# Routing of the tokens batch by batch inside cross-attention, with a fixed region of 13 tiles for each expert

### Which function is being tuned?

```python
x = x + self_attention(layernorm(x), wq, wk, wv, wo)
x = x + cross_attention(layernorm(x), context, Wq, bq, Wk, bk, Wv, bv, Wo, bo)
def ffn(x):                       # called with layernorm(x); its result is added to x
    feats = x.reshape(-1, d)      # 3200 x 256
    eid = argmax(feats @ centroids.T, axis=1)
    xhat = (feats - mu) * rsqrt(var + EPS)
    for e in range(8):
        h = xhat * gamma[e] + beta[e]
        y = feats + relu(h @ w1[e] + b1[e]) @ w2[e] + b2[e]     # 256 -> 1024 -> 256
        alpha = sigmoid(feats @ centroids[e])
        out = out + (eid == e) * (alpha * y + (1 - alpha) * feats)
```

### What does the change do?

The routing stage is gone. Its work is done in cross-attention's steps: in the step of batch b, GpSimd computes the features of b - 2, TensorE transposes those of b - 3, computes the affinities of b - 4 and the places of b - 5 within their experts (a product with a triangular matrix for this batch, one with the running counts), VectorE chooses the expert of b - 4, and GpSimd turns places into slots and sends the rows of b - 5. As the totals aren't known then, each expert has a fixed region of 13 tiles (the most that it can get), and a table of 20 entries, made after the last batch, says where each tile's rows lie. The rows that hold empty slots grow to 26,880 and are written in seven pieces, one after each group of values in self-attention, where they had been written at once at the start. The steps of the first six batches, instead of two, stand outside the loop. The tables of the experts are loaded in cross-attention's block, and the weights of the first two tiles are asked for at its end.

```diff
@@ -42,7 +43,9 @@
 NF = F // 128
 T = 256
 TILES = (B * S + E * (T - 1)) // T
-SLOTS = TILES * T
+MAXT = (B * S + T - 1) // T
+REGION = MAXT * T
+SLOTS = E * REGION + T
 ROWW = D + 1
...
-        AHEAD = {ROUNDS + 1: (FQ, FQ + 1), ROUNDS + 2: (FQ + 2, FQ + 3)}
+        AHEAD = {ROUNDS + 1: (FQ,), ROUNDS + 2: (FQ + 1, FQ + 2, FQ + 3)}
...
-            sp.wait_ge(x_loaded, 16 * (QUADS - 2))
-            sp.dma_start(xs.rearrange("(k p) d -> p k d", p=128),
-                         c.empty[:].unsqueeze(1).to_broadcast([128, SLOTS // 128, ROWW])).then_inc(c.xs_cleared, 16)
+            PIECE = SLOTS // (QUADS - 1)
+
+            def clear(n):
+
+                sp.dma_start(xs.rearrange("(n k p) d -> n p k d", n=QUADS - 1, p=128)[bass.ds(n, 1)].rearrange(
+                    "o p k d -> p (o k) d"), c.empty[:].unsqueeze(1).to_broadcast([128, PIECE // 128, ROWW])
+                             ).then_inc(c.xs_cleared, 16)
+
             def values_through(q):
...
                 values_through(q)
+                clear(q - 1)
...
-        K0, Q0, K1, MT1, V0, MT0, V1, V2, XT = range(9)
...
+        K0, Q0, K1, MT1, RT, V0, MT0, V1, V2, XT = range(10)
         KEYS = (K0, K1)
-        FILLS = 9
+        FILLS = 10
         PACKS = 5
+
+        def chosen(b):
+
+            if not isinstance(b, int):
+                return b - 3, b - 4, b - 5
+            return tuple(n if 0 <= n < B else None for n in (b - 3, b - 4, b - 5))
...
+            if f == RT:
+                return b - 3
...
+            for dst, src in ((c.gam, moe["gamma"]), (c.bet, moe["beta"]), (c.b1_sb, moe["b1"])):
+                sp.dma_start(dst[:], src).then_inc(c.tables, 16)
+            for dst, src in ((c.cen, moe["centroids"]), (c.b2_sb, moe["b2"])):
+                sp.dma_start(dst[:], src.rearrange("(o e) d -> o e d", o=1).to_broadcast([128, E, D])
+                             ).then_inc(c.tables, 16)
+            sp.wait_ge(c.tiles_ready, 2)
+            for j in range(2):
+                load_weights(sp, c, expert_of(sp, c, j), j, moe["w1"], moe["w2"])
...
+            def normalised_features(n):
+
+                pool.wait_ge(r_mv_ready, n + 1)
+                pool.sem_inc(pool_passed, 1)
+                pool.tensor_scalar(r_var[:], r_mv[:, 1:2], EPS, None, ALU.add).then_inc(r_eps_added, 1)
+                pool.wait_ge(r_eps_added, n + 1)
+                pool.tensor_tensor(r_rstd[:], r_var[:], c.minus_half[0:S, 0:1], ALU.pow).then_inc(r_rstd_ready, 1)
+                pool.tensor_copy(row_in[:], at_batch(c.x, n, slice(0, D))).then_inc(row_ready, 1)
+                pool.wait_ge(r_rstd_ready, n + 1)
+                pool.wait_ge(row_ready, n + 1)
+                reach(pool, r_filled, n)
+                pool.sem_inc(pool_passed, 1)
+                pool.tensor_scalar(feats[:], row_in[:], r_mv[:, 0:1], r_rstd[:], ALU.subtract,
+                                   ALU.mult).then_inc(feats_ready, 1)
+
+            def add_counts(n, p):
+
+                pool.wait_ge(onehot_ready, n + 1)
+                pool.tensor_tensor(counts[:, 1 - p], counts[:, p].bitcast(F32), onehot[:, p].bitcast(F32),
+                                   ALU.add).then_inc(counts_ready, 1)
+
+            def send_rows(n, p):
+
+                pool.wait_ge(r_copied, n + 3)
+                reach(pool, routed[p], (n - p) * 8)
+                pool.sem_inc(pool_passed, 1)
+                pool.tensor_copy(row_out[:, p], at_batch(c.x, n, slice(0, ROWW))).then_inc(row_copied, 1)
+                pool.tensor_tensor(place[:, 0], found[:, 1 - p, 1], region[:], ALU.add).then_inc(placing, 1)
+                pool.wait_ge(placing, n * 5 + 1)
+                pool.tensor_tensor(place[:, 1], place[:, 0], onehot[:, p].bitcast(F32), ALU.mult).then_inc(placing, 1)
+                pool.wait_ge(placing, n * 5 + 2)
+                pool.tensor_tensor(place_4[:], place[:, 1, 0:4], place[:, 1, 4:8], ALU.add).then_inc(placing, 1)
+                pool.wait_ge(placing, n * 5 + 3)
+                pool.tensor_tensor(place_2[:], place_4[:, 0:2], place_4[:, 2:4], ALU.add).then_inc(placing, 1)
+                pool.wait_ge(placing, n * 5 + 4)
+                pool.tensor_tensor(slot_f[:], place_2[:, 0:1], place_2[:, 1:2], ALU.add).then_inc(placing, 1)
+                pool.wait_ge(placing, n * 5 + 5)
+                pool.sem_inc(pool_passed, 1)
+                pool.tensor_copy(slot[:, p:p + 1], slot_f[:]).then_inc(slot_ready, 1)
+                pool.wait_ge(slot_ready, n + 1)
+                pool.wait_ge(row_copied, n + 1)
+                if isinstance(n, int) and n == 0:
+                    pool.wait_ge(c.xs_cleared, 16 * (QUADS - 1))
+                pool.sem_inc(pool_passed, 1)
+                pool.indirect_dma_start(out=xs, out_offset=bass.IndirectOffsetOnAxis(ap=slot[:, p:p + 1], axis=0),
+                                        in_=row_out[:, p], in_offset=None).then_inc(routed[p], 16)
+
+            def routing(b, p):
+
+                if not isinstance(b, int) or 0 <= b - 2 < B:
+                    normalised_features(b - 2)
+                _, found_now, placed_now = chosen(b)
+                if found_now is not None:
+                    add_counts(found_now, p)
+                if placed_now is not None:
+                    send_rows(placed_now, 1 - p)
...
+                routing(b, p)
 
             over_batches(pool, step)
+            for b in range(B, B + 5):
+                routing(b, b % 2)
+            for p in range(2):
+                pool.wait_ge(routed[p], 16 * (B // 2))
...
+            def routing(b, p):
+
+                turned_now, found_now, placed_now = chosen(b)
+                src = bank(p, RT)
+                act.wait_ge(r_filled, fill_of(b, RT) + 1)
+                if turned_now is not None:
+                    ins = act.copy(f_t[:], src[:, 2 * E:2 * E + KD * S])
+                parts = slice(0 if found_now is not None or b == B + 4 else 1, 2 if placed_now is not None else 1)
+                if parts.start < parts.stop:
+                    ins = act.copy(found[:, p, parts], src[0:S, E * parts.start:E * parts.stop].rearrange(
+                        "p (n e) -> p n e", e=E))
+                ins.then_inc(r_copied, 1)
...
                 exps(b, 1, 2)
+                if exists(b, RT):
+                    routing(b, p)
                 exps(b, 2, 0)
...
-            def route_stats(b):
-                dve.wait_ge(x2_ready, b + 1)
-                stats = (c.route_stats[:, b] if isinstance(b, int)
-                         else c.route_stats[:, bass.ds(b, 1), :].rearrange("p b s -> p (b s)"))
-                dve.bn_stats(stats, at_batch(c.x, b, slice(0, D)))
+            def route_stats(n):
+                dve.wait_ge(x2_ready, n + 1)
+                reach(dve, r_mv_ready, n)
+                dve.sem_inc(dve_passed, 1)
+                dve.bn_stats(r_stats[:], at_batch(c.x, n, slice(0, D))).then_inc(r_stats_ready, 1)
+
+            def route_moments(n):
+                dve.wait_ge(r_stats_ready, n + 1)
+                reach(dve, feats_ready, n)
+                dve.sem_inc(dve_passed, 1)
+                dve.bn_aggr(r_mv[:], r_stats[:]).then_inc(r_mv_ready, 1)
+
+            def choose(n, p, part):
+
+                if part > 0:
+                    dve.wait_ge(choice, n * 4 + part)
+                if part == 0:
+                    dve.wait_ge(r_copied, n + 2)
+                    dve.reduce_max(top[:, 0:1], found[:, p, 0], AX_X).then_inc(choice, 1)
+                elif part == 1:
+                    dve.scalar_tensor_tensor(out=best[:, 0], in0=found[:, p, 0], scalar=top[:, 0:1], in1=first_w[:],
+                                             op0=ALU.is_ge, op1=ALU.mult).then_inc(choice, 1)
+                elif part == 2:
+                    dve.tensor_tensor(best[:, 1], best[:, 0], nan_w[:], ALU.add).then_inc(choice, 1)
+                elif part == 3:
+                    dve.reduce_max(top[:, 1:2], best[:, 1], AX_X).then_inc(choice, 1)
+                else:
+                    reach(dve, slot_ready, n - 1)
+                    dve.sem_inc(dve_passed, 1)
+                    dve.tensor_scalar(onehot[:, p], best[:, 1], top[:, 1:2], None, ALU.is_equal
+                                      ).then_inc(onehot_ready, 1)
+
+            def tiles():
+
+                n = [0]
+
+                def link(ins):
+                    n[0] += 1
+                    ins.then_inc(table, 1)
+                    dve.wait_ge(table, n[0])
+
+                dve.wait_ge(r_copied, B + 2)
+                total = found[0:1, (B + 4) % 2, 0]
+                link(dve.tensor_tensor(full, total.unsqueeze(2).to_broadcast([1, E, MAXT]),
+                                       steps[:].unsqueeze(1).to_broadcast([1, E, MAXT]), ALU.is_gt))
+                link(dve.tensor_reduce(n_tiles, full, AX_X, ALU.add))
+                end, step, j = n_tiles, 1, 0
+                while step < E:
+                    dst = ends[j % 2]
```

(196 more changed lines are left out.)

204 lines of the change are left out of this document (7 added, 197 removed).

### What does the profiler show before the change?

How to read it: one execution, slowest core, us unless ns; L and a number is a source line. 1 busy time by engine, 2 the same in 40 slices (tenths; PEclk the granted TensorE clock), 3 DMA queues, 4 the chain that set the end, 5 groups by cost and what they waited for, 6 DMA issues and landing times. The chain is left out here.

```text
span 1634.5 us, 39265 instructions
## 1 busy us (share of the span) xinstructions
PE 1444.6 (88%) x12244; PEld 1249.5 (76%) x12244; DVE 963.9 (59%) x2371; ACT 758.2 (46%) x1830; POOL 557.3 (34%) x690
## 2 busy tenths in 40 slices
PE   4899899999999999599999999999977029999997
PEld 3688878888787878578888888888867028888886
DVE  5647474756666655367777777777752225555553
ACT  4547474646555565146555555555541002222221
POOL 5244343525252616322222222222201443333332
PEclk9999999999999999689999999999995559999999
DMA  5813030303021211377676667676621514555551
GB/s 183 238 25 82 1 80 0 80 10 70 22 59 30 50 41 43 98 200 187 190 185 189 186 189 188 186 191 184 177 58 49 151 53 157 178 173 189 183 184 52
DMA packets 160098, 195.82 MB, mean 120 GB/s; under 512 B 83742, under 2 KB 128453, under 8 KB 159782
## 3 DMA queue, kind: packets, MB, share of 16 engines
q1 hardware_dynamic: 154504, 186.19, 41.5%
q0 software_dynamic: 3968, 6.59, 1.3%
q10 hardware_dynamic: 1568, 2.30, 0.5%
HBM read 138.67 MB, written 58.11 MB: 120 GB/s over the span
## 5 line engine op out<-in xcount | busy, mean ns | idle before, releaser
L1244 DVE TENSOR_REDUCE row_max<-psb_s 100x1 f32<-100x361 f32 x512 | 263.4, 531 | 140.3 <-PE psb_s L1387 134.4
L1136 ACT ACTIVATE probs<-psb_t 121x400 f32<-121x400 f32 (+1 forms) x384 | 190.3, 507 | 114.7 <-PE psb_t L1397 112.0
L1387 PE MATMUL psb_s<-k,q 97*100 97x362 f32 x512 | 185.4, 364 | 15.4 <-DVE row_max L1244 9.5
L510 POOL TENSOR_TENSOR diag<-neg_ident,row_max 100x400 fp32r<-100x400 f32 x128 | 112.0, 896 | 184.3 <-DVE row_max L603 153.9
L1397 PE MATMUL psb_t<-q,k 98*121 98x200 f32 (+1 forms) x768 | 147.1, 274 | 2.1 <-ACT probs L1136 1.7
L2079 PE MATMUL psd_y<-w_sb,hid 128*128 128x256 f32 x640 | 144.5, 379 | 0.0
L2071 PE MATMUL psd_h<-h_in,w_sb 128*128 128x256 f32 x640 | 143.0, 382 | 1.4 <-ACT h_in L1937 1.4
L2071 PEld LDWEIGHTS psd_h<-h_in,w_sb 128*128 128x128 f32 x640 | 122.6, 192 | 18.6 <-issue 1.8
L2079 PEld LDWEIGHTS psd_y<-w_sb,hid 128*128 128x128 f32 x640 | 120.1, 190 | 15.5
L1397 PEld LDWEIGHTS psb_t<-q,k 98*121 98x121 f32 (+1 forms) x768 | 125.4, 184 | 6.2 <-ACT probs L1136 2.7
L1387 PEld LDWEIGHTS psb_s<-k,q 97*100 97x100 f32 x512 | 86.0, 168 | 41.4 <-DVE row_max L1244 27.4
(11 more groups left out here) (226 smaller groups left out, 3596.1 us busy)
## 6 DMA issues: line engine op xcount, KB each, us to landing
w_sb<-in_w SPq DMA_DIRECT2D x40, 1024.0 KB, 7.7
packed_keys<-k_st SPq DMA_DIRECT2D x32, 724.0 KB, 3.6
k<-packed_keys SPq DMA_DIRECT2D x64, 362.0 KB
v_rows<-v_tok SPq DMA_DIRECT2D x32, 400.0 KB
v_ext<-v_rows SPq DMA_DIRECT2D x32, 400.0 KB
q<-packed_queries SPq DMA_DIRECT2D x64, 200.0 KB
k<-packed_keys SPq DMA_DIRECT2D x64, 181.0 KB
packed_queries<-q_st SPq DMA_DIRECT2D x128, 50.0 KB, 2.6
```

What stands on the lines that cost most here:

```text
L510: pool.tensor_tensor(diag[:, g % 2], c.neg_ident[0:S, 0:S].unsqueeze(1).to_broadcast([S, GH, S]), row_max[:, g // 2 % 2, g % 2].unsqueeze( ...
L1136: act.activation(probs[0:KT[kt], u % 2, kt], ps_t[i % 2][0:KT[kt], 0:4 * S], ACT.Exp, scale=HD2 ** -0.5).then_inc(probs_ready, 1)
L1244: dve.reduce_max(row_max[:, p, h:h + 1], ps_s[h % 2][0:S, 0:S2], AX_X).then_inc(max_ready, 1)
L1387: pe.matmul(ps_s[h % 2][0:S, 0:S2E], q2[0:97, p, u, g, S * a:S * (a + 1)], k2[0:97, p, u, g], start=True, stop=True).then_inc(scores_ready, 1)
```

### How long did it take before?

| | before |
|---|---|
| median of 3 runs | 1639.34 us (1637.56 to 1639.75) |
| profiled execution | 1636.23 us, span 1634.5 us |
| TensorE busy | 1444.6 us (88%) |
| VectorE busy | 963.9 us (59%) |
| ScalarE busy | 758.2 us (46%) |
| GpSimd busy | 557.3 us (34%) |
| DMA | 195.82 MB, 120 GB/s over the span |
| w_sb<-in_w, 40 transfers | 1024.0 KB each, 7.7 us from issue to landing (median) |
| routed_rows<-empty, 1 transfer | 5140.0 KB, 20.1 us |
| granted TensorE clock | 1.00 from 705 to 1186 us, 0.50 from 1245 to 1270 us |

### Faster or slower?

The edit saved 4.5% of the run time.

The kernel after takes 1565.61 us (median of 4 runs, 1563.73 to 1566.67) where the one before takes 1638.45 us beside it (1637.54 to 1639.75): a ratio of 0.9554, 95% interval 0.9537 to 0.957.

What follows compares the result with a forecast made beforehand. TensorE was taken to set the pace in cross-attention (busy 471.29 of 481.00 us), so work added there is paid in full. Sum: 1639.3 - 73 (routing stage) + 25 (loop) - 1 (clearing) = 1590 us, range 1571 to 1612.

Steps and rivals of the forecast that it cites:

- 36 us left and 73 saved: Last residual to first expert tile's statistics: some 36 us instead of 108.8 with the routing stage removed, 73 us saved.
- 12 us from the residual to the request for the weights: Tail for the last batch after cross-attention: statistics to counts, about 17 linked small operations for tile tables, estimated 12 us.
- 21 us for 4 MB of weights: Before the first expert tile: four 1024 KB transfers in a row take 21 us, first load of rows behind them.
- 3 us for the moved clearing: Start of self-attention: the single clearing ahead of the first values becomes seven pieces on idle queues, 3 us given back.
- 0.7 us a batch on TensorE and 3 us for VectorE: Cross-attention loop: added TensorE products cost 22 us for 32 batches, VectorE's extra steps between the maxima 3 us more.
- The last piece of the clearing before the key bias's store: The clearing's last piece stands before the key bias's store: 2 us lost.
- The strongest way to the other side: Cross-attention: new fills make TensorE wait for GpSimd, VectorE, ScalarE, 2.5 us each batch; about 1650 us; slower given 0.04.

### Why was the prediction wrong: faster was right, two terms of the sum were not?

- The main cause of the gain was named rightly. Routing batch by batch under cross-attention shortens the stretch from the last residual to the first expert tile's statistics from 108.8 to 37.3 us. These 71.5 us are the whole gain (70.2 us between the two traces, 72.8 by the medians); what the change cost in cross-attention and what it gave in self-attention nearly cancel. The prediction had 36 us left and 73 saved. With only the sends put back behind the last batch that stretch took 65.5 us, so 28.2 us come from sending early and 43.3 from computing early.
- That those 36 us came out so close is luck: two errors cancel. It put 12 us from the residual to the request for the weights, and it was 22.2 (1221.54 to 1243.78 us). GpSimd works off the last batches one after the other: from one send of rows to the next it is 7.0 us where a batch's features are still to be computed, and 4.0 to 4.3 us for the three behind them. With all sends put behind the last slot the request came after 16.3 us. It put 21 us for 4 MB of weights with the first rows behind them, and it was 12.0 us from the first weights' request to the load of rows, and 3.1 more to the statistics. The four weight transfers landed 5.3 to 11.7 us after their requests, the last at 1258.1 us, 14.3 us after the first request; the rows landed 0.7 us after it. The load of rows hardly waited for them, as it is issued only when the sends have landed and the block has ended: the last send landed 6.8 us after its issue, and GpSimd needed 2.7 us more to drain. With the weights held back until all sends had landed the load did wait, 10.7 us to the statistics, and nothing was gained.
- **The step that failed most: self-attention.** The prediction gave it 3 us for the moved clearing and nothing for the other split of the fills ahead. It was 16.8 us, and with that figure the sum would have come to about 1576, inside the range. The one clearing of 5.1 MB stood ahead of the first stores of values, VectorE waited 7.4 us for one of them and TensorE 6.9 us for VectorE; moved alone, in the kernel before, it took 9.7 us off (1630.2 against 1639.87 us), and the first exponential came 7.2 us earlier. The prediction saw that transfer in the timeline and guessed 3 us instead of asking what the stores behind it waited for. The line of the diff that moves one of the four fills made ahead from the round before the last into the last was passed over. With it alone put back the kernel took 1574.67 us, 9.1 more: the extra fill covers TensorE's wait for GpSimd's low part of the outputs, 16.4 us in seven places before and 9.6 after. The rest of what self-attention gained behind its first exponential (8.3 us) is the clock: two of the waits before were followed by 0.50, one after, at 1.7 us each.
- **The second step that was off: the cost in the loop.** It put 0.7 us a batch on TensorE and 3 us for VectorE, 25 us in all; cross-attention became 18.2 us longer. The loop itself, by the transfers of the maxima, cost 12.4 us, 0.39 us a batch; the rest, 5.8 us, lies behind the last of those transfers. The mechanism was right: with the routing products issued twice the kernel took 19.4 us more. The size was too large because part of the first set filled idle time (9.7 us of 481 before, 5.4 after), and because VectorE's steps brought TensorE no new waits: it waited 6.8 us for the maxima in 481 us before, and 1.5 after. The 5.8 us behind the loop are a term that the prediction did not have.
- That missing term is the clock. TensorE's granted clock in the last step of cross-attention was 0.51 from 1204.6 to 1215.0 us, after a wait of 1.08 us for ScalarE's exponentials; before, after a wait of 0.79 us at the same place, it stayed at 1.00. From the last transfer of the maxima to the last residual it is 18.6 us instead of 12.7, and the lower clock lacks 5.1 us of full speed in it. With the sends put last the same wait was 1.09 us, the clock stayed at 1.00 for 12 us, and the way was 14.9 us; with the weights held back it was 1.10 us, the clock lacked 3.4 us, and the way was 17.0. Less what the clock lacked, the three are 13.4, 14.6 and 13.6 us. So most of the 5.8 us is the clock, read from these rows; no run changed it alone, and why it fell is open.
- The last piece of the clearing before the key bias's store cost nothing: that store landed while TensorE was still at work, and the way from the last exponential of self-attention to the first of cross-attention became 1.3 us shorter, not 2 longer.
- The strongest way to the other side, waits for other engines in every batch, did not come. In 481 us of the loop TensorE waited 1.5 us for VectorE and no time for GpSimd, though GpSimd's busy time went from 116.5 to 245.7 us.

The sum against the traces: -16.8 in self-attention for -3, -1.3 for +2, +18.2 for +25, -71.5 for -73, +1.1 in the experts for 0. That is -70.2 where -49 was forecast, and 13.8 of the 21.2 us between them lie in self-attention.

The Trainium skill, page "DMA: Bandwidth & Descriptors", section "Queues, rings and completion order", says that each DMA engine takes turns, packet by packet, between the queues that have work for it. By that rule GpSimd's last send shares the engines with the weights and does not stand behind all of them, and the trace agrees: issued at 1245.07 us, beside the weights, it landed in 6.8 us, before two of the four weight transfers that were asked for from 1243.78 to 1246.37 us (at 1255.1 and 1258.1 us). It was slowed all the same: the send before, ahead of the weights, took 2.8 us, and the median of all 32 was 3.1, though one in the middle of cross-attention took 6.3. Inside one queue the runs show a wait for what is ahead: the load of rows took 3.1 us to the statistics with the weights nearly out of the way and 10.7 us behind them.

### What carries over to other kernels?

When a diff moves work out of one stage, price each of its lines in the other stages too: here two small side changes, one transfer out of the way of the first stores and one fill moved into a wait, gave nearly as much as the routing cost in cross-attention. A large transfer that nothing waits for is not free if stores that something waits for follow it on its queue; look at the waits of the engines behind it. On TensorE, nearly full here, the first work added cost less (12.4 us) than the same products added again (18.6), so the idle time of that stage (9.7 us of 481 here) is what can come off the cost.

### What did the runs show of the hardware?

- A wait of 2.3 to 2.4 us of TensorE in the middle of self-attention was followed by a granted clock of 0.50 in some places and by 1.00 in others: in two of seven places in the kernel before, in three of seven with the old split of the fills. A wait of 1.4 us there was followed by 0.50 in none of seven, but one of 1.3 us before another product was (542.5 us). Each time the lower clock lasted about 3.5 us and lacked 1.7 us of full speed; three runs with the self-attention of the kernel after had none of it, and their exponentials there took 571.6 to 571.8 us where the kernel after took 573.1.
- Four weight transfers of 1 MB, asked for from 1243.78 to 1246.37 us with little beside them, landed 5.3, 8.2, 9.6 and 11.7 us after their requests, so 4 MB took 14.3 us, where 21 us had been estimated from the median of 7.7 us for one. A load of rows issued on the same queue at 1255.75 us landed in 3.0 us.
- In the kernel after, GpSimd starts an indirect transfer 0.93 to 0.99 us after the slot that it depends on is written, on top of the 1.04 to 1.28 us (median 1.14) of the transfer's own instruction. In the kernel before, 32 in a row with their slots ready come every 1.29 us.
